# Moving four input loads from the sync queue to ScalarE's queue, with new instruction orders on five engines

## The chip, the cores and the metric

The kernel runs on one core of one Trainium2 chip. The metric is device microseconds of one execution, taken as the median over several executions. Five engines work side by side, each through its own list of instructions, and wait for one another with semaphores: TensorE (PE; its weight loads are the row PEld), VectorE (DVE), ScalarE (ACT), GpSimd (POOL) and SyncE (SP). Here SP only issues DMAs.

## What is computed

One gated cross-attention layer and one gated feed-forward layer, each with quantised inputs. `x` is (4, 256, 256), the context (4, 256, 256), the three weights 256 x 1024 in one or the other direction.

```python
x = x + tanh(g_xattn[0]) * xattn(layernorm(x), ctx_2048)
x = x + tanh(g_ffn[0]) * ffn(layernorm(x), w_gate, w_up, w_down, ln_weight)

def xattn(x, weight):              # fp8 quantisation, scales per 1x128 and per 128x128
    return einsum('emk,enk->emn', quant_dequant_act_1x128(x), quant_dequant_weight_128x128(weight))

def ffn(x, w_gate, w_up, w_down, ln_weight):   # 8-bit activations, ternary weights
    h = silu(bit_linear(x, w_gate)) * bit_linear(x, w_up)
    return bit_linear(rms_norm(h, ln_weight), w_down)
```

The ternary weights need the mean of the absolute values of each whole weight; the fp8 step of the context needs a maximum over 128 x 128 blocks.

## The kernel before

The 1024 rows of `x` are 8 tiles of 128 rows, two tiles ("a pair") for each of the 4 batches. The first half of tiles (0 to 3) and of the context (batches 0 and 1) goes through the attention's quantisation first, the second half follows. The steps, with the names of the helper functions:

- Load: SP issues x tile 0 (`load_x_tile`, L313), pair 1 (`load_x(1)`, L310, tiles 2 and 3), context half 0 (`load_ctx`, L316), the two gate scalars (`load_gates`, L329 and L330), pairs 2 and 3, context half 1, then the weights (L320, L323, L326) and `lnw` (L342). ScalarE issues x tile 1 (L574) ahead of its table load (L575).
- x quantisation, first half: `x_stats` (DVE, L774) and `x_aggr` (L778) give mean and variance, `centre_x` subtracts the mean (ACT L583, one tile each on DVE L782 and POOL L382), `x_amaxes` (DVE L788) takes block maxima over four tiles, `root_1` (POOL) the root, `scale_x` (POOL L389) multiplies, and `halve_x` (ACT L595), `small_x` and `low_x` (DVE) split the result into three fp8 parts, which `turn_x` (PE L1148) transposes; `move_x` (ACT L619) copies them out. `x_gains` (POOL L413) keeps the scales for later.
- Context quantisation: `ctx_amax` (DVE L836), `turn_ctx_max` (PE L1134), `ctx_column_max` (DVE L843), `ctx_diagonal` (ACT L589), `spread_ctx_max` (PE L1138), `ctx_clip` and `ctx_invert` (DVE L848, L854), `scale_ctx` (POOL L398), three parts, `turn_ctx` (PE L1148, into ps_u), `move_ctx` (ACT L623).
- Weights: `abs_sum` (ACT L608), `weight_sum` (PE L1144), `weight_scale` and `weight_invert` (DVE), `round_weights`, `ternary`, `turn_weights` (PE L1201), `move_weights` (ACT L627 or DVE L882).
- Attention: `attn` (PE L1184), `add_attn` (DVE L894, L900; tiles 6 and 7 partly on ACT and POOL), then layer norm and 8-bit quantisation of the result: `x1_stats`, `x1_aggr`, `centre_x1` (POOL L452), `row_amax2` (DVE L920), `root_2` (POOL L446, L448), `row_max2` (DVE L927), `row_invert2`, `quant_2` (ACT L653), `turn_q2`, `move_q2` (DVE L939).
- Feed-forward, tile by tile: `gate` and `up` (PE L1227), the silu `gate` (ACT L667), `gated` (DVE L948), `square_sum` (ACT L675), `weigh_h` (POOL L479, DVE L956), `h_amax` (DVE L960), `root_3` (POOL), `row_max3` and `row_invert3` (DVE L966, L972), `quant_3`, `turn_q3` (PE L1256), `move_q3` (ACT L691), `down` (PE L1278, L1279), `residual` (DVE L985), and the stores by SP (L346, L349).

No planner sets the order: every engine's list is the sequence of calls at the end of its block, written out by hand, and each helper waits for the semaphores of what it reads. So a call that stands earlier in one engine's list holds up all calls behind it until its own semaphore has come.

Of the kernel before, what the change touches and what calls it, by code (L numbers as in the profile page):

```python
# [8 lines left out]
F32 = mybir.dt.float32  # L9
# [30 lines left out]
def flamingo_gated_block(  # L40
# [13 lines left out]
    J = S // P  # L54
# [15 lines left out]
    with ExitStack() as stack:  # L70
# [236 lines left out]
        @block.sync  # L307
        def _(sp):
            def load_x(b):
                sp.dma_start(x_sb[:, b * J:(b + 1) * J, :], x_v[:, b]).then_inc(d_x[b], 16)  # L310

            def load_x_tile(j):
                sp.dma_start(x_sb[:, j, :], x_v[:, 0, j]).then_inc(d_x[0], 16)  # L313

            def load_ctx(i):
                sp.dma_start(ctx_sb[:, i * HB * K:(i + 1) * HB * K, :].rearrange("p (b n) d -> p b n d", n=K),  # L316
                             ctx_v[:, i * HB:(i + 1) * HB]).then_inc(d_ctx[i], 16)

# [24 lines left out]
            for b in range(B - 1):  # L343
                for t in range(J * b, J * (b + 1)):
                    wait_y(sp, t)
                sp.dma_start(out_v[:, b], y[:, J * b:J * (b + 1), :]).then_inc(s_out, 16)  # L346
            for j in range(J):
                wait_y(sp, T - J + j)
                sp.dma_start(out_v[:, B - 1, j], y[:, T - J + j, :]).then_inc(s_out, 16)  # L349
            sp.wait_ge(s_out, 16 * (B - 1 + J))  # L350

        @block.gpsimd
        def _(pool):
# [169 lines left out]
            centre_x1(0)  # L523
            ctx_gain(1)
            x_gains(1)
            weight_unit(UP)
            attn_gain(2)
            weight_unit(DOWN)
            root_2(0)
            attn_gain(3)  # L530
# [3 lines left out]
            ternary(DOWN)  # L534
            row_scales(1)
            quant_2(1)
# [6 lines left out]
            weigh_h(1)  # L543
            root_2(3)
            centre_x1(7)
            root_3(1)
            weigh_h(2)
            weigh_h(3)
            row_scales(3)
            down_gains(0)  # L550
            root_3(2)
            down_gains(1)
            root_3(3)
            quant_3(1)
            root_3(4)
            weigh_h(5)
# [16 lines left out]
        def _(act):  # L573
            act.dma_start(x_sb[:, 1, :], x_v[:, 0, 1]).then_inc(d_x_second, 16)  # L574
            act.preload_act_table(ACT.Silu)  # L575

# [122 lines left out]
            centre_x(0)  # L699
# [3 lines left out]
            halve_x(0)  # L703
            centre_x(4)
            gates_tanh()
            centre_x(5)
            abs_sum(GATE)
            move_x(0)
            centre_x(6)
            abs_sum(UP)  # L710
            ctx_diagonal(1)
            move_ctx(0)
            abs_sum(DOWN)
            round_weights(UP)
            move_weights(0)
            halve_ctx(1)
            halve_x(1)
            centre_x1(1)
            move_weights(2)
            move_weights(3)  # L720
# [7 lines left out]
            centre_x1(4)  # L728
            part_attn(7)
            centre_x1(5)  # L730
# [3 lines left out]
            quant_2(2)  # L734
            centre_x1(6)
            gate(2)
            move_weights(4)
# [7 lines left out]
            move_down_sums()  # L745
            move_q3(0)
            gate(5)
# [17 lines left out]
            move_q3(7)  # L765

        @block.vector
        def _(dve):
# [212 lines left out]

            def residual(t):
# [19 lines left out]
            x_stats(5)  # L1002
            x_aggr(4)
            ctx_column_max(0)
            small_x(0)
            x_aggr(5)
            x_stats(6)
            ctx_clip(0)
            x_aggr(6)
            ctx_invert(0)  # L1010
            low_x(0)
            ctx_amax(1)
            x_stats(7)
            halve_ctx(0)
            small_ctx(0)
            low_ctx(0)
            weight_scale(GATE)
            x_aggr(7)
            weight_invert(GATE)
            ctx_column_max(1)  # L1020
            round_weights(GATE)
            x_amaxes(1)
            ternary(GATE)
            weight_scale(UP)
            x_max(1)
            weight_invert(UP)
            x_invert(1)
            ctx_clip(1)
            add_attn(0)
            ctx_invert(1)  # L1030
            add_attn(1)
            x1_stats(0)
            move_weights(1)
            x1_aggr(0)
            weight_scale(DOWN)
            ternary(UP)
            x1_stats(1)
            small_ctx(1)
            weight_invert(DOWN)
            x1_aggr(1)  # L1040
            low_ctx(1)
            small_x(1)
            low_x(1)
            row_amax2(0)
            add_attn(2)
            row_max2(0)
            x1_stats(2)
            row_invert2(0)
            x1_aggr(2)
# [15 lines left out]
            row_amax2(2)  # L1065
            x1_stats(6)
            row_max2(2)
            add_attn(7)
            row_invert2(2)
            x1_aggr(6)  # L1070
            x1_stats(7)
            gated(1)
            h_amax(0)
            x1_aggr(7)
            gated(2)
            row_max3(0)
            move_q2(2)
            row_invert3(0)
            h_amax(1)
            row_amax2(3)  # L1080
            row_max3(1)
            row_max2(3)
            gated(3)
            row_invert3(1)
            row_invert2(3)
            move_weights(5)
            h_amax(2)
            gated(4)
            h_amax(3)
            row_max3(2)  # L1090
            move_q2(3)
            row_invert3(2)
            gated(5)
            row_max3(3)
            weigh_h(4)
            row_invert3(3)
# [19 lines left out]
            residual(5)  # L1116
            residual(6)
# [3 lines left out]
        def _(pe):  # L1121
# [162 lines left out]
            turn_x(0)  # L1284
            weight_sum(GATE)
            turn_ctx_max(1)
# [3 lines left out]
            attn(0)  # L1290
            attn(1)
            turn_weights(0)
            turn_weights(1)
            weight_sum(DOWN)
            attn(2)
            attn(3)
            turn_weights(2)
# [8 lines left out]
            up(0)  # L1306
            attn(7)
            turn_q2(1)
            gate(1)
            up(1)  # L1310
            gate(2)
            turn_weights(4)
            up(2)
            turn_q2(2)
# [3 lines left out]
            turn_weights(5)  # L1318
# [46 lines left out]
```

## Time and profile before

| | us |
|---|---|
| median of 3 runs | 74.30 (74.30 to 74.58) |
| the profiled execution | 74.58 |
| its span, first to last instruction | 72.8 |
| outside the span | 1.78 |

The trace belongs to one execution of 74.58 us, 0.28 us above the median. Times below are microseconds from the start of its span. An engine's row with square brackets says how long the engine sat idle before the row and who ended that.

### The profile page before, as it was taken

To read this page: it belongs to the slowest core of one execution; us is meant where nothing else is said; L and a number is where in the kernel's file an instruction comes from. 1 tells how busy PE (TensorE), PEld (TensorE's weight loads), DVE (VectorE), ACT (ScalarE), POOL (GpSimd) and SP (SyncE) were. 2 spreads that over 40 slices of the span, in tenths; PEclk is the share of its full clock that TensorE was granted. 3 is DMA by queue.
4 is the path that set the end of the run, shared out by engine and by line. 5 is a ranking of instruction groups with operands and counts; after the bars stand their busy time and mean duration, and the time that the engine had idled before them with its cause. 6 is when DMAs were issued, how large, how long until landed. Compare 5 with 4: busy or idle time off the path is not lost.

```text
span 72.8 us, 1386 instructions
## 1 busy us (share of the span) xinstructions
PE 49.1 (67%) x400; PEld 33.7 (46%) x400; DVE 62.0 (85%) x155; ACT 55.3 (76%) x84; POOL 58.7 (81%) x89
## 2 busy tenths in 40 slices
PE   0000248999899555546883896939999996959940
PEld 0000028879786464422230542616564744848920
DVE  0197999889789998989999999899999998997440
ACT  3370075998899999694799999999999999973300
POOL 6816838739899998989999998999999989559900
DMA  0889999999200000000000000000000000000185
GB/s 9 285 253 292 336 365 364 347 401 414 104 0 5 9 0 0 5 0 0 0 0 0 5 0 0 0 0 9 0 0 0 0 0 5 0 0 9 62 334 180
DMA packets 5003, 6.90 MB, mean 95 GB/s; under 512 B 260, under 2 KB 3844, under 8 KB 4996
## 3 DMA queue, kind: packets, MB, share of 16 engines
q1 hardware_dynamic: 4852, 6.69, 27.0%
q10 hardware_dynamic: 144, 0.13, 0.5%
q8 instruction: 3, 0.05, 0.3%
q14 instruction: 4, 0.03, 0.1%
HBM read 5.77 MB, written 1.05 MB: 94 GB/s over the span
## 4 chain that ended last, share of the span: by engine, by line
POOL 29%; PE 17%; issue 15%; DVE 15%; DMA 12%; SPq 4%; ACT 4%; POOLq 0%; DVEq 0%
DMA wg_sb<-in_L_ffn_w_gate_dram 12%; POOL hw L479 5%; DVE amax L960 5%; DVE h L948 4%; PE ps_u L1227 4%; PE ps_d L1278 4%; POOL m L448 3%; ACT w_junk L608 3%; POOL c_v L398 3%; POOL x_v L389 3%; PE ps_x L1278 2%; PE ps_g L1227 2%; POOL x1c L452 2%; PE ps_spare L1256 2%; POOL w_tern L508 2%
## 5 line engine op out<-in xcount | busy, mean ns | idle before, releaser
L479 POOL TENSOR_TENSOR hw<-h,lnw 128x1024 f32<-128x1024 f32 x6 | 14.2, 2364 | 0.3 <-DVE m L966 0.2
L948 DVE SCALAR_TENSOR_TENSOR h<-ps_u,row_scale,silu 128x1024 f32<-128x1024 f32 x8 | 10.2, 1278 | 0.4 <-issue 0.4
L667 ACT ACTIVATE silu<-ps_g,row_scale 128x1024 f32<-128x1024 f32 x8 | 8.9, 1111 | 1.1 <-PE ps_g L1227 1.1
L1227 PE MATMUL ps_u<-wuT,q2T 128*128 128x512 f16 x32 | 8.2, 377 | 2.3 <-DVE h L948 2.1
L960 DVE TENSOR_REDUCE amax<-hw 128x1 f32<-128x1024 f32 x8 | 9.7, 1207 | 0.0
L1227 PE MATMUL ps_g<-wgT,q2T 128*128 128x512 f16 x32 | 8.2, 379 | 1.4 <-ACT silu L667 1.4
L675 ACT ACTIVATE h_sq<-h 128x1025 f16<-128x1025 f32 x8 | 8.5, 1066 | 0.1
L1134 PE MATMUL ps_x<-ident_f,c_pmax 128*32 128x128 f32 x4 | 1.2, 414 | 8.7 <-DVE c_pmax L836 8.7
L1278 PE MATMUL ps_d<-wdT,q3T 128*128 128x256 f16 x48 | 6.2, 272 | 1.0 <-DVE y L985 0.7
L691 ACT ACTIVATE q3T<-ps_spare 128x512 f32<-128x512 f32 x8 | 4.9, 608 | 2.4 <-PE ps_spare L1256 2.4
L774 DVE BATCH_NORM_STATS2 bn<-x_sb 128x6 f32<-128x256 f32 x8 | 3.1, 409 | 3.3 <-DMA x_sb<-in_x_dram 3.3
L398 POOL TENSOR_TENSOR c_v<-ctx_sb,c_inv 128x1024 f32<-128x1024 f32 x2 | 4.1, 2046 | 1.5 <-DVE c_inv L854 1.5
L1256 PE MATMUL ps_spare<-ident,q 128*128 128x128 f16 x64 | 4.9, 219 | 0.6 <-POOL q L497 0.6
L1227 PEld LDWEIGHTS ps_u<-wuT,q2T 128*128 128x128 f16 x32 | 2.6, 96 | 5.9 <-issue 3.9
L1278 PEld LDWEIGHTS ps_d<-wdT,q3T 128*128 128x128 f16 x48 | 4.4, 97 | 2.1 <-issue 1.3
L1227 PEld LDWEIGHTS ps_g<-wgT,q2T 128*128 128x128 f16 x32 | 2.7, 97 | 5.0 <-issue 2.7
L1256 PEld LDWEIGHTS ps_spare<-ident,q 128*128 128x128 f16 x64 | 4.0, 98 | 1.9 <-POOL q L497 1.1
L1201 PE MATMUL ps_spare<-ident,w_tern 128*128 128x128 f16 x48 | 4.2, 250 | 0.8 <-ACT wgT L627 0.8
L389 POOL TENSOR_TENSOR x_v<-xc,x_inv 128x1024 f32<-128x1024 f32 x2 | 3.8, 1900 | 1.1 <-DVE x_inv L802 1.0
L497 POOL TENSOR_SCALAR q<-hw,inv 128x1024 f32<-128x1024 f32 x3 | 3.4, 1117 | 1.6 <-DVE inv L972 1.6
L683 ACT ACTIVATE q<-hw,inv 128x1024 f32<-128x1024 f32 x4 | 4.6, 1154 | 0.0
L1201 PEld LDWEIGHTS ps_spare<-ident,w_tern 128*128 128x128 f16 x48 | 3.8, 114 | 1.8 <-DVE w_tern L877 1.2
(129 smaller groups left out, 156.6 us busy)
## 6 DMA issues: line engine op xcount, KB each, us to landing
ctx_sb<-in_ctx_dram SPq DMA_DIRECT2D x2, 512.0 KB, 5.5
wg_sb<-in_L_ffn_w_gate_dram SPq DMA_DIRECT2D x1, 1024.0 KB, 8.4
wu_sb<-in_L_ffn_w_up_dram SPq DMA_DIRECT2D x1, 1024.0 KB, 10.9
wd_sb<-in_L_ffn_w_down_dram SPq DMA_DIRECT2D x1, 1024.0 KB, 11.7
x_sb<-in_x_dram SPq DMA_DIRECT2D x3, 256.0 KB, 4.6
out_dram<-y SPq DMA_DIRECT2D x3, 256.0 KB, 2.0
lnw<-in_L_ffn_ln_weight_dram SPq DMA_DIRECT2D x1, 512.0 KB, 9.8
out_dram<-y SPq DMA_DIRECT2D x2, 128.0 KB, 2.1
```

What stands on the lines that cost most here:

```text
L389: pool.tensor_tensor(x_v8[:, ts, :].rearrange("p t (k d) -> p t k d", k=K), xc[:, ts, :].rearrange("p t (k d) -> p t k d", k=K), x_inv[:, ...
L398: pool.tensor_tensor(c_v8[:, cs, :].rearrange("p r (k d) -> p r k d", k=K), ctx_sb[:, cs, :].rearrange("p r (k d) -> p r k d", k=K), c_inv ...
L479: pool.tensor_tensor(hw[:, t % HW_BUFS, :], h[:, t % 3, 0:F], lnw[:, :], ALU.mult).then_inc(s_hw[t], 1)
L667: act.activation(silu[:, t % 2, :], ps_g[:, :], ACT.Silu, scale=row_scale[:, t, GATE:GATE + 1]).then_inc(s_silu, 1)
L675: act.activation(h_sq[:, :], h[:, t % 3, :], ACT.Square, scale=Q_UNIT * F**-0.5, accum_out=sumsq[:, t:t + 1]).then_inc(s_sumsq, 1)
L691: act.activation(q3T[:, t % 2].rearrange("p c m -> p (c m)").bitcast(F32), spare[t % 2], ACT.Copy).then_inc(s_q3T[t], 1)
L948: dve.scalar_tensor_tensor(h[:, t % 3, 0:F], ps_u[:, :], row_scale[:, t, UP:UP + 1], silu[:, t % 2, :], ALU.mult, ALU.mult).then_inc(s_h, 1)
L960: dve.tensor_reduce(amax3[:, t:t + 1], hw[:, t % HW_BUFS, :], AX.X, ALU.max, apply_absolute_value=True).then_inc(s_amax3, 1)
L1201: last = pe.transpose(ps_wT[n][:, c * P:(c + 1) * P], src, ident[:, :])
L1227: last = pe.matmul(ps[:, c * BANK:(c + 1) * BANK], q2T[:, (t // J) % 2, t % J, k, :], wT[:, k, c * BANK:(c + 1) * BANK], start=(k == 0), s ...
L1256: last = pe.transpose(ps_q3T[t % 2][:, c * P:(c + 1) * P], low_half(q3[:, t % 2, c * P:(c + 1) * P]), ident[:, :])
L1278: pe.matmul(ps_down[t], q3T[:, t % 2, c, :], wdT[:, c, :], start=(c == 0), stop=False)
```

## The change

Pair 1 of x and both gate scalars are issued by ScalarE: pair 1 between x tile 1 and the table load, the scalars behind the table load. On SP, context half 0 now follows x tile 0 directly, and everything behind it moves up by the four loads that left. `centre_x(0)` goes from ACT to POOL, ahead of `root_1(0)`; `centre_x1(0)` and `centre_x1(1)` change places between POOL and ACT; `move_q3(7)` goes from ACT to a new copy on DVE. All else is order. The core of the diff:

```diff
             load_x_tile(0)
-            load_x(1)
             load_ctx(0)
-            load_gates()
             load_x(2)
...
+            centre_x(0)
             root_1(0)
+            x_gains(0)
             scale_x(0)
-            x_gains(0)
             scale_ctx(0)
-            ctx_gain(0)
             centre_x(7)
             root_1(1)
-            weight_unit(GATE)
+            ctx_gain(0)
             attn_gain(0)
...
             act.dma_start(x_sb[:, 1, :], x_v[:, 0, 1]).then_inc(d_x_second, 16)
+            act.dma_start(x_sb[:, J:2 * J, :], x_v[:, 1]).then_inc(d_x[1], 16)
             act.preload_act_table(ACT.Silu)
+            act.dma_start(gates_row[:, 0:1], g_xattn.unsqueeze(0)).then_inc(d_gates, 16)
+            act.dma_start(gates_row[:, 1:2], g_ffn.unsqueeze(0)).then_inc(d_gates, 16)
...
+            def move_q3(t):
+                dve.wait_ge(s_q3p, t + 1)
+                if t >= 2:
+                    dve.wait_ge(s_dmm, t - 1)
+                dve.tensor_copy(q3T[:, t % 2].rearrange("p c m -> p (c m)").bitcast(F32),
+                                spare[t % 2]).then_inc(s_q3T[t], 1)
...
             residual(5)
+            move_q3(7)
             residual(6)
```

On SP, at the start of the program (rows of before, then of the change), the loads stand in this order:

```order
L313 DMA x_sb<-in_x_dram 128x256
L310 DMA x_sb<-in_x_dram 128x512
L316 DMA ctx_sb<-in_ctx_dram 128x4x256
L329 DMA gates_row<-in_g_xattn_dram 1x1
L330 DMA gates_row<-in_g_ffn_dram 1x1
L310 DMA x_sb<-in_x_dram 128x512 x2
```

```order
L313 DMA x_sb<-in_x_dram 128x256
L316 DMA ctx_sb<-in_ctx_dram 128x4x256
L310 DMA x_sb<-in_x_dram 128x512 x2
L316 DMA ctx_sb<-in_ctx_dram 128x4x256
L320 DMA wg_sb<-in_L_ffn_w_gate_dram 128x8x256
```

The context stands second and pairs 2 and 3 follow it at once; pair 1 and the scalars are gone from this queue.

On ACT, from the table load to the first weight sum (rows of before, then of the change):

```order
L575 ACT_TABLE_LOAD
L583 ACTIVATE xc<-x_sb,mv 128x256 x3
L589 ACTIVATE c_diag<-ident_f,c_cmax 32x8
L595 ACTIVATE x_parts<-x_v8 128x1024
L583 ACTIVATE xc<-x_sb,mv 128x256
L579 ACTIVATE tanh_g<-ps_x 128x2
L583 ACTIVATE xc<-x_sb,mv 128x256
L608 ACTIVATE w_junk,w_abs<-wg_sb 128x2048
```

```order
L571 ACT_TABLE_LOAD
L572 DMA gates_row<-in_g_xattn_dram 1x1
L573 DMA gates_row<-in_g_ffn_dram 1x1
L581 ACTIVATE xc<-x_sb,mv 128x256 x2
L587 ACTIVATE c_diag<-ident_f,c_cmax 32x8
L593 ACTIVATE x_parts<-x_v8 128x1024
L577 ACTIVATE tanh_g<-ps_x 128x2
L581 ACTIVATE xc<-x_sb,mv 128x256 x3
L606 ACTIVATE w_junk,w_abs<-wg_sb 128x2048
```

The tanh of the gates now stands right behind `halve_x(0)`, and three tiles of x are centred between it and the gate weight's sum, where one was.

On DVE, from `gated(1)` to `row_max2(3)` (rows of before, then of the change; `h` is `gated`, `amax3` `h_amax`, `m3` `row_max3`):

```order
L948 SCALAR_TENSOR_TENSOR h<-ps_u,row_scale,silu 128x1024
L960 TENSOR_REDUCE amax3<-hw 128x1
L910 BN_AGGR mv2<-bn2 128x2
L948 SCALAR_TENSOR_TENSOR h<-ps_u,row_scale,silu 128x1024
L966 TENSOR_SCALAR m3<-amax3,m3 128x1
L939 TENSOR_SCALAR q2T<-ps_x 128x512
L972 RECIPROCAL inv3<-m3 128x2
L960 TENSOR_REDUCE amax3<-hw 128x1
L920 TENSOR_REDUCE amax2<-x1c 128x2
L966 TENSOR_SCALAR m3<-amax3,m3 128x1
```

```order
L944 SCALAR_TENSOR_TENSOR h<-ps_u,row_scale,silu 128x1024
L956 TENSOR_REDUCE amax3<-hw 128x1
L906 BN_AGGR mv2<-bn2 128x2
L935 TENSOR_SCALAR q2T<-ps_x 128x512
L962 TENSOR_SCALAR m3<-amax3,m3 128x1
L944 SCALAR_TENSOR_TENSOR h<-ps_u,row_scale,silu 128x1024
L968 RECIPROCAL inv3<-m3 128x2
L956 TENSOR_REDUCE amax3<-hw 128x1
L916 TENSOR_REDUCE amax2<-x1c 128x2
L944 SCALAR_TENSOR_TENSOR h<-ps_u,row_scale,silu 128x1024
L962 TENSOR_SCALAR m3<-amax3,m3 128x1
```

The short steps `move_q2(2)` and `row_max3(0)` now stand ahead of `gated(2)`, and `gated(3)` ahead of the row maxima that it followed.

## Rows read from the trace of the kernel before

**Rows 1.** The page, busy time (share of the span) and instructions of each engine.
```profile
PE 49.1 (67%) x400; PEld 33.7 (46%) x400; DVE 62.0 (85%) x155; ACT 55.3 (76%) x84; POOL 58.7 (81%) x89
```

**Rows 2.** Busy time by stretch: stretch, its length, PE, PEld, DVE, ACT, POOL, clock, DMA.
```profile
3.31:20.32 17.01, 9.75 (x66) 8.27 (x67) 15.27 (x41) 10.70 (x17) 10.85 (x14) 1.00 0.93 313
20.32:66.09 45.77, 35.50 (x299) 22.41 (x298) 43.90 (x107) 42.16 (x65) 42.21 (x55) 1.00 0.01 1
66.09:72.80 6.71, 3.87 (x41) 3.07 (x38) 2.88 (x7) 1.19 (x2) 3.13 (x6) 1.00 0.44 159
```

**Rows 3.** Timeline of DVE, rows after idle time: start, duration, line, tile, [idle <-releaser].
```profile
5.70 1.22 DVE L788 TENSOR_REDUCE x_amax<-xc 128x8 f32<-128x1024 f32 x1 [0.23 <-ACT xc L583]
...
20.32 0.61 DVE L894 SCALAR_TENSOR_TENSOR x<-ps_u,gain,x_sb 128x128 f32<-128x128 f32 x2 [0.73 <-PE ps_u L1184]
...
29.12 0.34 DVE L927 TENSOR_SCALAR m<-amax,m 128x1 f32<-128x1 f32 x2 [0.35 <-POOL m L448]
...
46.13 0.69 DVE L920 TENSOR_REDUCE amax<-x1c 128x2 f32<-128x512 f32 x1 [0.35 <-POOL x1c L452]
...
60.34 1.29 DVE L948 SCALAR_TENSOR_TENSOR h<-ps_u,row_scale,silu 128x1024 f32<-128x1024 f32 x1 [0.39 <-issue]
```

**Rows 4.** DMA issues of x tile 1 (ACTq) and tile 0 (SPq): size, us to landing.
```profile
x_sb<-in_x_dram ACTq DMA_DIRECT2D x1, 128.0 KB, 2.8
x_sb<-in_x_dram SPq DMA_DIRECT2D x1, 128.0 KB, 2.6
```

**Rows 5.** Line L310, the three pair loads from SP: issue to landing.
```profile
DMA to landing us min/median/max: 2.9/4.6/4.9
```

**Rows 6.** Timeline of the start: issue of pair 1, first statistics that read it, ACT's centrings.
```profile
1.15 0.42 SPq L310 DMA_DIRECT2D x_sb<-in_x_dram  x1
...
4.07 0.41 DVE L774 BATCH_NORM_STATS2 bn<-x_sb 128x6 f32<-128x256 f32 x1
...
4.18 1.31 ACT L583 ACTIVATE xc<-x_sb,mv 128x256 f32<-128x256 f32 x3 [1.76 <-DVE mv L778]
```

**Rows 7.** Stretches of the load, columns as in rows 2; last two: DMA share, GB/s.
```profile
2.50:3.50 1.00, 0.00 (x0) 0.00 (x0) 0.19 (x1) 0.00 (x0) 1.00 (x6) 1.00 1.06 381
3.50:4.50 1.00, 0.00 (x0) 0.00 (x0) 1.00 (x6) 0.32 (x1) 0.05 (x1) 1.00 0.72 192
```

**Rows 8.** Timeline from 9 to 16: `x_gains`, `abs_sum(GATE)`, `low_ctx(0)` (L829), PE up to `turn_ctx(0)`.
```profile
9.49 0.21 POOL L413 TENSOR_TENSOR x_gain<-x_m,x_inv 128x8 f32<-128x8 f32 x1
...
12.62 1.91 ACT L608 ACTIVATE w_junk<-wg_sb 128x2048 f16<-128x2048 f32 x1 [0.53 <-DMA wg_sb<-in_L_ffn_w_gate_dram]
...
14.68 0.59 PE L1144 MATMUL ps_d<-w_abs,ones 128*128 128x1 f32 x2 [0.20 <-ACT w_junk L608]
...
14.62 0.68 DVE L829 TENSOR_SCALAR c_parts<-c_parts 128x1024 fp8e4<-128x1024 fp8e4 x1
...
15.19 0.63 PE L1134 MATMUL ps_x<-ident_f,c_pmax 128*32 128x128 f32 x2
...
15.76 2.74 PE L1148 MATMUL ps_u<-ident,c_parts 128*128 128x128 f16 x24
```

**Rows 9.** Timeline of POOL: `scale_ctx(1)`, and the root that `row_max2(0)` waits for.
```profile
21.70 1.90 POOL L398 TENSOR_TENSOR c_v<-ctx_sb,c_inv 128x1024 f32<-128x1024 f32 x1
...
28.37 0.71 POOL L448 TENSOR_TENSOR m<-ve,half 128x2 f32<-128x2 f32 x1
```

**Rows 10.** Timeline from 41 to 46: silu of tile 2, `move_weights(4)`, `centre_x1(7)`.
```profile
41.27 1.09 ACT L667 ACTIVATE silu<-ps_g,row_scale 128x1024 f32<-128x1024 f32 x1
...
42.26 1.01 ACT L627 ACTIVATE wdT<-ps_spare 128x1024 f16<-128x1024 f16 x1
...
45.55 0.48 POOL L452 TENSOR_SCALAR x1c<-x,mv 128x256 f32<-128x256 f32 x1
```

**Rows 11.** Timeline of the end: `down(6)` and `move_q3(7)`.
```profile
67.84 1.03 PE L1278 MATMUL ps_d<-wdT,q3T 128*128 128x256 f16 x8
...
68.01 0.60 ACT L691 ACTIVATE q3T<-ps_spare 128x512 f32<-128x512 f32 x1 [0.98 <-PE ps_spare L1256]
```

More of the change, by code:

```diff
@@ L522, in _ @@
             attn_gain(1)
-            centre_x1(0)
+            weight_unit(GATE)
+            weight_unit(UP)
             ctx_gain(1)
             x_gains(1)
-            weight_unit(UP)
+            weight_unit(DOWN)
             attn_gain(2)
-            weight_unit(DOWN)
+            attn_gain(3)
+            centre_x1(1)
             root_2(0)
-            attn_gain(3)
             round_weights(DOWN)
@@ L703, in _ @@
             halve_x(0)
+            gates_tanh()
             centre_x(4)
-            gates_tanh()
             centre_x(5)
+            centre_x(6)
             abs_sum(GATE)
             move_x(0)
-            centre_x(6)
+            ctx_diagonal(1)
             abs_sum(UP)
-            ctx_diagonal(1)
             move_ctx(0)
-            abs_sum(DOWN)
             round_weights(UP)
             move_weights(0)
+            abs_sum(DOWN)
             halve_ctx(1)
             halve_x(1)
-            centre_x1(1)
             move_weights(2)
+            centre_x1(0)
             move_weights(3)
@@ L728, in _ @@
             centre_x1(4)
+            centre_x1(5)
             part_attn(7)
-            centre_x1(5)
             move_q2(1)
@@ L734, in _ @@
             quant_2(2)
+            move_weights(4)
+            gate(2)
             centre_x1(6)
-            gate(2)
-            move_weights(4)
             square_sum(1)
@@ L1002, in _ @@
             x_stats(5)
+            ctx_column_max(0)
             x_aggr(4)
-            ctx_column_max(0)
             small_x(0)
-            x_aggr(5)
             x_stats(6)
             ctx_clip(0)
-            x_aggr(6)
+            x_aggr(5)
             ctx_invert(0)
             low_x(0)
+            x_stats(7)
+            x_aggr(6)
             ctx_amax(1)
-            x_stats(7)
             halve_ctx(0)
             small_ctx(0)
+            x_aggr(7)
             low_ctx(0)
+            ctx_column_max(1)
+            x_amaxes(1)
             weight_scale(GATE)
-            x_aggr(7)
             weight_invert(GATE)
-            ctx_column_max(1)
+            x_max(1)
             round_weights(GATE)
-            x_amaxes(1)
-            ternary(GATE)
             weight_scale(UP)
-            x_max(1)
             weight_invert(UP)
             x_invert(1)
+            ternary(GATE)
+            add_attn(0)
             ctx_clip(1)
-            add_attn(0)
+            x1_stats(0)
             ctx_invert(1)
+            ternary(UP)
             add_attn(1)
-            x1_stats(0)
+            x1_aggr(0)
             move_weights(1)
-            x1_aggr(0)
-            weight_scale(DOWN)
-            ternary(UP)
             x1_stats(1)
             small_ctx(1)
+            weight_scale(DOWN)
+            x1_aggr(1)
             weight_invert(DOWN)
-            x1_aggr(1)
             low_ctx(1)
@@ L1043, in _ @@
             low_x(1)
+            add_attn(2)
             row_amax2(0)
-            add_attn(2)
+            x1_stats(2)
             row_max2(0)
-            x1_stats(2)
+            x1_aggr(2)
             row_invert2(0)
-            x1_aggr(2)
             add_attn(3)
@@ L1065, in _ @@
             row_amax2(2)
+            add_attn(7)
+            row_max2(2)
             x1_stats(6)
-            row_max2(2)
-            add_attn(7)
             row_invert2(2)
+            x1_stats(7)
             x1_aggr(6)
-            x1_stats(7)
             gated(1)
@@ L1074, in _ @@
             x1_aggr(7)
+            move_q2(2)
+            row_max3(0)
             gated(2)
-            row_max3(0)
-            move_q2(2)
             row_invert3(0)
@@ L1080, in _ @@
             row_amax2(3)
+            gated(3)
             row_max3(1)
             row_max2(3)
-            gated(3)
+            move_weights(5)
+            row_invert2(3)
+            h_amax(2)
             row_invert3(1)
-            row_invert2(3)
-            move_weights(5)
-            h_amax(2)
             gated(4)
-            h_amax(3)
             row_max3(2)
             move_q2(3)
+            h_amax(3)
             row_invert3(2)
+            row_max3(3)
             gated(5)
-            row_max3(3)
+            row_invert3(3)
             weigh_h(4)
-            row_invert3(3)
             residual(0)
@@ L1284, in _ @@
             turn_x(0)
+            turn_ctx_max(1)
             weight_sum(GATE)
-            turn_ctx_max(1)
             turn_ctx(0)
@@ L1290, in _ @@
             attn(0)
+            turn_weights(0)
             attn(1)
[L1292 removed]
+            attn(2)
             turn_weights(1)
+            turn_weights(2)
+            attn(3)
             weight_sum(DOWN)
[L1295 to L1297 removed]
             turn_weights(3)
```

37 lines of the change are left out of this document (16 added, 21 removed).

## The prediction

> **What bounds the kernel now.** I read the busy times by engine first [rows 1]: no engine is free enough to be ignored, and VectorE (DVE) is the fullest, 62.0 of 72.8 us. Then the same by stretch [rows 2], cut where DVE's waits change their character. From 3.31 to 20.32 DVE is busy 15.27 of 17.01 us and waits in between; the DMA engines are busy 93% of that stretch, so the loads run as fast as they can be moved. From 20.32 to 66.09 DVE is busy 43.90 of 45.77 us, ScalarE (ACT) 42.16 and POOL 42.21. The last stretch, 6.71 us, is a chain of PE, ACT and DVE. So there are two rules for pricing. Up to 20.32 the time is a chain: loads, x statistics, block maxima, context maxima, transposes, first attention. A step counts if the next engine waits for it. Behind 20.32 DVE's work is the time, and an order can gain only what DVE's waits cost. The whole sum there is 45.77 - 43.90 = 1.87 us, and the longest rows with a wait [rows 3] are 0.35 (for POOL's root), 0.35 (for POOL's centring) and 0.39 (no engine is named). An order cannot be worth much more than that, and it can cost as much, because ACT and POOL have less than 4 us of slack over the 45.77.
>
> The sum is made against the profiled execution: 72.8 us of span and 1.78 around it, 74.58. That is 0.28 above the median of 74.30, so the same difference is put on the median at the end. A measurement of this kernel can tell a change from no change from about 0.5% on, 0.37 us.
>
> **The loads.** Pair 1 was issued on the sync queue at 1.15 [rows 6] and landed 2.9 us later (the shortest of the three, [rows 5]), at 4.05. The statistics that read it began at 4.07 [rows 6] with no idle time ahead of them: there is no slack at all, and everything up to 20.32 hangs on them. In the new kernel ScalarE issues the pair right behind x tile 1, at about the same moment, so nothing is won in its start. What changes is its company: on the sync queue it was ahead of the context, now the context's 512 KB follow x tile 0 there and run beside it. Tile 0 on one queue and tile 1 on the other, issued together, landed after 2.6 and 2.8 us [rows 4]: two queues do run side by side, neither first. At 381 GB/s (2.5 to 3.5, [rows 7]) the pair's 256 KB take 0.67 us alone. Bounds for its delay: 0, if the context starts slowly, since the stretch behind it moved only 192 GB/s (3.5 to 4.5, [rows 7]) and two queues may fill it; and 0.67, if the two share byte for byte. Nothing here excludes either, and I take the middle, **+0.34**.
>
> The rows speak for a second queue: 381 GB/s while both had work, 192 when the sync queue was alone. The Trainium skill says otherwise ("DMA: Bandwidth & Descriptors", section "Issuing engines are not separate DMA queues"): DMAs of all issuing engines run on the same 16 DMA engines and interleave, and a second issuer saves only the issue time. By the rows alone this term would be 0 and the sum 0.34 less; by the rule it is between 0.34 and 0.67.
>
> The context itself gains nothing: `ctx_amax(0)` stands behind `x_invert(0)` on DVE in both orders. The other loads are issued earlier by the four that left SP, but the DMA engines were 93% busy [rows 2], and the one wait on a weight, 0.53 us ahead of `abs_sum(GATE)` [rows 8], disappears for another reason (below). Gain 0. The three issues that ACT takes over, 0.42 us each by the row of pair 1 [rows 6], fit into the 1.76 us in which ACT idled ahead of its first centring [rows 6]: cost 0; without that cover 1.26. Moving `centre_x(0)` to POOL costs 0, since POOL idles there, and gains 0: ACT's last centring waits for the third mean, not for ACT. DVE's wait of 0.23 (the first of [rows 3]) stays.
>
> **3.3 to 20.3, the orders.** `x_gains` (0.21 us, [rows 8]) now stands ahead of `scale_x(0)` on POOL. It delays `low_ctx(0)`, which ended at 14.62 + 0.68 = 15.30 [rows 8], to 15.51 at most. But `turn_ctx(0)` started only at 15.76, because PE first did `weight_sum(GATE)` (14.68, 0.59 us) and `turn_ctx_max(1)` (0.63) [rows 8]. The second is now ahead of the first and done early. The first comes later: two more tiles are centred on ACT ahead of `abs_sum(GATE)`, 2 x 1.31 / 3 = 0.87 us [rows 6], less the 0.53 of idle time there [rows 8], so 0.34. `weight_sum(GATE)` then runs from 15.02 to 15.61, and `turn_ctx(0)` starts at about 15.65. Term **-0.1**; bounds -0.46 (only `low_ctx` counts) and +0.2 (`x_gains` counts fully). `ternary(GATE)` moves behind the second weight's scale, but DVE waited 0.73 us for the first attention there (the second of [rows 3]), which covers it.
>
> **20.3 to 33.** `ctx_invert(1)` now stands behind `ctx_clip(1)` and one `x1_stats`, so `scale_ctx(1)` (21.70, [rows 9]) starts about 0.41 us later, the price of one such statistics step [rows 6], and POOL's root (28.37, [rows 9]) with it. DVE pulls one statistics step of 0.41 ahead of its wait for that root (the third of [rows 3]), so the two nearly cancel; POOL also has `weight_unit(GATE)` there now. Term **+0.1**; bounds -0.35 (the wait goes) and +0.41.
>
> **33 to 66.** `move_weights(4)` (1.01 us) stands ahead of the silu of tile 2, which was at 41.27 [rows 10], and `gated(2)` waits for that silu. DVE does `move_q2(2)` and `row_max3(0)` in the meantime, and ACT's sum is unchanged: **+0.15**, bounds 0 and 1.01. `centre_x1(7)` stands ahead of `root_2(3)` on POOL now (it was at 45.55, [rows 10]), so DVE's wait of 0.35 for it (the fourth of [rows 3]) should go: **-0.3**, bounds -0.35 and 0. The wait of 0.39 at 60.34 (the last of [rows 3]) names no engine; I leave it, **0**, bounds -0.39 and 0.
>
> **The end.** ACT copied the last transpose from 68.01 to 68.61, after idling for it, while PE was in `down(6)` until 68.87 [rows 11]. The copy on DVE is covered in the same way, and `residual(6)` behind it waits for `down(6)` anyway: **0**, bounds 0 and +0.2 (if DVE's copy outlasts the cover of 0.26).
>
> **Sum:** 0.34 - 0.1 + 0.1 + 0.15 - 0.3 = +0.19 us. Span 73.0, execution 74.77; on the median 74.49, so **74.5 us**, no change that can be told.
>
> **The rivals.**
> 1. Slower: pair 1 and the context share byte for byte. The pair lands at 4.72, the x statistics start 0.67 late, and the chain hands that on to the first attention at 20.32: 74.30 + 0.19 + 0.33 = 74.8. It decides from a landing later than about 4.57 (a term of 0.52). For it: no slack at 4.07, and equal landing of two equal loads on two queues [rows 4]. Against it: the pair goes in runs of 2 KB and the context in runs of 1 KB, which may favour the pair, and the slow start of the context [rows 7].
> 2. Faster: the two queues together move more, the pair is not delayed (-0.15 in all), and the new orders also remove DVE's wait at 29.12, so that term is -0.35 and not +0.1: 74.30 - 0.60 = 73.7; with the wait at 60.34 gone too, 73.3. For it: 381 against 192 GB/s [rows 7], and three waits of DVE that an order could fill. Against it: POOL's path to the root gets longer.
> 3. The moved loads do nothing: the pair lands as before, the context's head start has no taker, and the orders cancel: 74.30 - 0.15, about 74.2. In the numbers this is also no change.
>
> **How the numbers follow.** Forecast (pair late by a part, orders cancelling) 0.26, rival 3 0.12: no change 0.38. Rival 1, 0.36, since the loss sits on a chain without slack and one step could reach it alone. Rival 2, 0.26, since it needs two things at once. No change is 73.93 to 74.67. The range reaches down to rival 2 with some of the second wait, 73.5, and up past rival 1 with half of the upper bounds of the 20-to-33 term and the silu term (0.15 and 0.4 us, not both), 75.2. All lower bounds together would give 72.8 us, all upper ones 76.8; so many at once are left out.
>
> **What would show it.** In the new profile: the pair's landing from ACT's queue (4.05 as before, 4.4 by the forecast, 4.7 by rival 1) and the start of DVE's third statistics row; the start of `turn_ctx(0)` against 15.76 plus that delay; the start of the first `add_attn` against 20.32; DVE's idle rows at the root of `root_2(0)`, at `row_amax2(3)` (should be none) and ahead of the last `gated`; DVE's busy time per stretch behind the first attention. The prediction is wrong if the first attention is not within 0.1 to 0.6 us later, or if DVE's idle sum behind it differs from 1.87 by over half a microsecond.

## The result: slower by 0.9%

The changed kernel takes 75.25 us, the median of 6 runs (75.15 to 75.63); the kernel before takes 74.31 beside it (6 runs, 74.21 to 74.58). The ratio is 1.0089 with a 95% interval of 1.0049 to 1.0129. The forecast of no change (73.93 to 74.67) missed, and 75.25 lies just above the range of 73.5 to 75.2; the ratio times the 74.30 of the time before gives 74.96, inside it. Every ratio here leaves out executions that took over 1.5% more than the fastest of the same kernel. The profiled execution of the change took 75.57 us, 73.8 of it span, 0.32 above the median; the trace of before, 74.58.

First the busy times by engine and the stretches, as in [rows 1] and [rows 2]; the third stretch is longer by the 1.0 us that the span has gained, and the fourth row is the second stretch once more, from the new time of the first attention:

```profile
PE 48.0 (65%) x400; PEld 32.1 (44%) x400; DVE 63.0 (85%) x156; ACT 54.0 (73%) x82; POOL 58.5 (79%) x90
```

```profile
3.31:20.32 17.01, 7.69 (x62) 6.28 (x62) 14.32 (x37) 9.31 (x15) 8.86 (x13) 1.00 0.91 314
20.32:66.09 45.77, 35.40 (x289) 21.91 (x290) 44.40 (x112) 42.85 (x65) 43.00 (x54) 0.96 0.01 2
66.09:73.80 7.71, 4.88 (x51) 3.96 (x49) 4.21 (x9) 0.60 (x1) 4.13 (x8) 1.00 0.38 136
...
21.16:66.93 45.77, 35.86 (x296) 22.54 (x297) 44.30 (x109) 42.35 (x65) 43.54 (x55) 0.96 0.01 2
```

The loss is in the first stretch: DVE works 14.32 us of it and worked 15.27 [rows 2]. Behind the first attention it is as full as before: 44.30 of 45.77, against 43.90. The timeline of the change shows where the first stretch went. These are the two issues at 1.16 and DVE's row of each step that [rows 3] showed:

```profile
1.16 0.46 ACTq L570 DMA_DIRECT2D x_sb<-in_x_dram  x1
1.16 0.42 SPq L316 DMA_DIRECT2D ctx_sb<-in_ctx_dram  x1
...
5.64 0.43 DVE L770 BATCH_NORM_STATS2 bn<-x_sb 128x6 f32<-128x256 f32 x1 [1.52 <-DMA x_sb<-in_x_dram]
...
7.29 1.22 DVE L784 TENSOR_REDUCE x_amax<-xc 128x8 f32<-128x1024 f32 x1 [0.23 <-ACT xc L581]
...
21.16 0.59 DVE L890 SCALAR_TENSOR_TENSOR x<-ps_u,gain,x_sb 128x128 f32<-128x128 f32 x2
...
29.67 0.69 DVE L916 TENSOR_REDUCE amax<-x1c 128x2 f32<-128x512 f32 x1 [0.29 <-POOL x1c L446]
...
46.98 0.68 DVE L916 TENSOR_REDUCE amax<-x1c 128x2 f32<-128x512 f32 x1
...
61.33 1.28 DVE L944 SCALAR_TENSOR_TENSOR h<-ps_u,row_scale,silu 128x1024 f32<-128x1024 f32 x1 [0.39 <-issue]
...
71.00 0.48 DVE L988 SCALAR_TENSOR_TENSOR y<-ps_x,down_gain,x 128x256 f32<-128x256 f32 x1 [0.50 <-PE ps_x L1283]
```

The first bracket is the whole case. DVE had no idle time ahead of its third statistics row at 4.07 [rows 6]; now it idles 1.52 us there, for the DMA of pair 1, and starts 1.57 later. Going down the list, the maxima are 1.59 later (7.29 against 5.70), the first attention 0.84 (21.16 against 20.32), the last `gated` 0.99 (61.33 against 60.34), the last residual 1.00 (it ran at 70.00 before). Of what entered at 5.64, 0.75 us went between the maxima and the first attention, where DVE's wait of 0.73 [rows 3] is gone; the rest is still there at the end, and a little more. The loads of the change, by size and time to landing:

```profile
ctx_sb<-in_ctx_dram SPq DMA_DIRECT2D x2, 512.0 KB, 5.5
x_sb<-in_x_dram SPq DMA_DIRECT2D x2, 256.0 KB, 5.2
x_sb<-in_x_dram ACTq DMA_DIRECT2D x1, 256.0 KB, 4.5
x_sb<-in_x_dram ACTq DMA_DIRECT2D x1, 128.0 KB, 2.7
```

Pair 1 is the third row: 4.5 us, where it took 2.9 on the sync queue [rows 5]. The DMA engines did move a little more:

```profile
2.50:3.50 1.00, 0.00 (x0) 0.00 (x0) 0.22 (x1) 0.43 (x1) 1.00 (x6) 1.00 0.98 341
3.50:4.50 1.00, 0.00 (x0) 0.00 (x0) 0.61 (x3) 0.00 (x0) 0.22 (x2) 1.00 1.03 316
```

341 and 316 GB/s stand where [rows 7] had 381 and 192. More bytes were moved in the two microseconds than in that execution, but DVE's bytes came later. That the second queue raised the rate is not shown: e12 below, with pair 1 on the sync queue again, moved 398 and 378.

### The profile page after: what moved, and what is told of

Same layout as the page of the kernel before. It is cut to its first block, busy times and chain, and to the rows that moved or that the text cites. A ratio compares the mean times of both kernels' runs of the same rounds, so it can differ in the third digit from the quotient of the medians.

```text
span 73.8 us, 1386 instructions
## 1 busy us (share of the span) xinstructions
PE 48.0 (65%) x400; PEld 32.1 (44%) x400; DVE 63.0 (85%) x156; ACT 54.0 (73%) x82; POOL 58.5 (79%) x90
## 4 chain that ended last, share of the span: by engine, by line
DVE 45%; PE 16%; issue 15%; POOL 12%; DMA 6%; ACT 1%; DVEq 1%; ACTq 1%; POOLq 0%
DVE h L944 7%; DVE amax L956 6%; DMA x_sb<-in_x_dram 6%; DVE x L896 4%; PE ps_u L1231 4%; PE ps_d L1282 4%; DVE x_amax L784 3%; POOL c_v L392 3%; DVE x L890 3%; PE ps_spare L1260 3%; PE ps_x L1282 2%; DVE bn L902 2%; POOL m L442 2%; DVE w_tern L873 2%; DVE w_int L857 2%
## 5 line engine op out<-in xcount | busy, mean ns | idle before, releaser
L473 POOL TENSOR_TENSOR hw<-h,lnw 128x1024 f32<-128x1024 f32 x6 | 13.4, 2239 | 0.0
L689 ACT ACTIVATE q3T<-ps_spare 128x512 f32<-128x512 f32 x7 | 4.1, 599 | 1.5 <-PE ps_spare L1260 1.5
L1205 PE MATMUL ps_spare<-ident,w_tern 128*128 128x128 f16 x48 | 3.7, 219 | 1.8 <-DVE x L896 0.8
L483 POOL TENSOR_SCALAR down_gain<-m,inv,w_unit 128x1 f32<-128x1 f32 x8 | 4.7, 586 | 0.0
L581 ACT ACTIVATE xc<-x_sb,mv 128x256 f32<-128x256 f32 x5 | 2.2, 499 | 3.3 <-DVE mv L774 3.3
```

Of the source, the lines that this page charges most:

```text
L473: pool.tensor_tensor(hw[:, t % HW_BUFS, :], h[:, t % 3, 0:F], lnw[:, :], ALU.mult).then_inc(s_hw[t], 1)
L483: pool.tensor_scalar(down_gain[:, t:t + 1], m3[:, t, 0:1], inv3[:, t, 1:2], w_unit[:, DOWN:DOWN + 1], ALU.mult, ALU.mult).then_inc(s_dgain, 1)
L689: act.activation(q3T[:, t % 2].rearrange("p c m -> p (c m)").bitcast(F32), spare[t % 2], ACT.Copy).then_inc(s_q3T[t], 1)
```

## The experiments

Theory A: the late pair is the loss, and the orders give a little. Theory B: the new orders cost it. First the two halves of the change apart.

**e1: the orders alone.** The loads go back to the sync queue.

```diff
 load_x_tile(0)
+load_x(1)
 load_ctx(0)
+load_gates()
...
-            act.dma_start(x_sb[:, J:2 * J, :], x_v[:, 1]).then_inc(d_x[1], 16)
...
-            act.dma_start(gates_row[:, 0:1], g_xattn.unsqueeze(0)).then_inc(d_gates, 16)
-            act.dma_start(gates_row[:, 1:2], g_ffn.unsqueeze(0)).then_inc(d_gates, 16)
```

> The changed kernel's orders with all four loads back on the sync queue. Theory A (the late pair is what costs; pair 1 landed at 5.62 from ACT's queue, 1.57 us later than before, and its delay is handed on nearly whole): the pair lands at 4.0 to 4.1 again, the third statistics row starts at about 4.1, and the time falls by 1.0 to 1.6 us from 75.25 to 73.7 to 74.3, at or under before. Theory B (the orders cost, and the delay is mostly absorbed by TensorE's faster transposes at 17.1): the pair lands early, but the time stays at 74.8 to 75.3.

Measured: 74.41 us, a little over what theory A expected, ratio 0.9969 (0.9932 to 1.0006). Rows of its timeline:

```profile
4.12 0.43 DVE L773 BATCH_NORM_STATS2 bn<-x_sb 128x6 f32<-128x256 f32 x1
...
19.63 0.60 DVE L893 SCALAR_TENSOR_TENSOR x<-ps_u,gain,x_sb 128x128 f32<-128x128 f32 x2
...
59.84 1.28 DVE L947 SCALAR_TENSOR_TENSOR h<-ps_u,row_scale,silu 128x1024 f32<-128x1024 f32 x1 [0.39 <-issue]
...
69.50 0.48 DVE L991 SCALAR_TENSOR_TENSOR y<-ps_x,down_gain,x 128x256 f32<-128x256 f32 x1 [0.50 <-PE ps_x L1286]
```

This is the best comparison of the study, since every order is that of the change. The change is later by 1.52 at the statistics (5.64 against 4.12), by 1.53 at the first attention, 1.49 at the last `gated` and 1.50 at the last residual. Between these two executions nothing of the delay is absorbed. They differ by as much in time (75.57 and 74.07); over all runs the ratios differ by 0.0120, 0.9 us, because this execution of e1 is its fastest and that of the change is above its median. Other executions with an early pair lose some of its lead elsewhere: e3 below has its third statistics row at 3.98, but reaches the first attention only at 20.38, where its `turn_ctx(0)` took 2.72 us and e1's 1.50.

**e2: the loads alone**, with the orders of before (pair 1 and the gates on ScalarE, the four calls taken from SP).

> The orders of before with only the loads moved to ScalarE. Theory A: the pair lands at about 5.6 and the time is 75.3 to 75.9, before plus 1.0 to 1.6. Theory B: the loads alone cost under 0.4 us, 74.3 to 74.7.

Measured: 75.37 us, ratio 1.0099 (1.0065 to 1.0134). The pair lands 4.3 us after its issue, and DVE's third statistics row is

```profile
5.51 0.43 DVE L771 BATCH_NORM_STATS2 bn<-x_sb 128x6 f32<-128x256 f32 x1 [1.39 <-DMA x_sb<-in_x_dram]
```

The loads by themselves bring the whole loss, as far as the intervals can tell. Theory B falls.

**e3 and e12: the change with pair 1 back on the sync queue**, only the gates left on ScalarE. e12 is the same kernel once more.

```diff
 load_x_tile(0)
+load_x(1)
 load_ctx(0)
...
-            act.dma_start(x_sb[:, J:2 * J, :], x_v[:, 1]).then_inc(d_x[1], 16)
```

> The changed kernel with pair 1 back on the sync queue between x tile 0 and the context, both gate scalars still issued by ScalarE. Theory A: like the run with all loads undone, within 0.2 us, pair landing at 4.0 to 4.1. If the scalars' issue on ACT costs by itself, this one is slower than that run by over 0.2 us.

> The change with pair 1 back on the sync queue ahead of the context and the gates left on ScalarE, once more, to see whether its gain holds. If the orders gain by themselves once the pair is early, the ratio is 0.990 to 0.998 again and the pair lands 2.8 to 3.0 us after its issue. If the first gain was chance, the interval holds 1.000 in its middle.

Measured: e3 74.34 us, ratio 0.9939 (0.9905 to 0.9973), third statistics row at 3.98; e12 74.26, ratio 0.9979 (0.9945 to 1.0013), row at 4.29. The pair lands after 2.8 and 3.1 us. The gates on ScalarE cost nothing that can be told (e1 had 0.9969). The first gain may be partly chance: the second interval holds 1.000. The two together say that this version is at most a few tenths of a per cent faster than before, and over 1% faster than the change.

**Why the pair is late.** Is it ScalarE's queue as such, or the company of the context? e4 holds the context back until the pair has landed (SP waits), e5 lets half of it, 256 KB, run beside the pair and holds back the other half.

e4:

```diff
 load_x_tile(0)
+sp.wait_ge(d_x[1], 16)
 load_ctx(0)
```

e5:

```diff
 load_x_tile(0)
-load_ctx(0)
+            sp.dma_start(ctx_sb[:, 0:K, :], ctx_v[:, 0]).then_inc(d_ctx[0], 16)
+            sp.wait_ge(d_x[1], 16)
+            sp.dma_start(ctx_sb[:, K:2 * K, :], ctx_v[:, 1]).then_inc(d_ctx[0], 16)
```

> The changed kernel in which the sync queue waits until pair 1 has landed before it issues context half 0: the pair has no company but x tile 0 and tile 1. If sharing with the context is what delays the pair, it lands at about 4.0 to 4.2 from ScalarE's queue; if ScalarE's queue itself is slow for a second load, it lands at 5 or later all the same. The time is no verdict, as the context and all loads behind it start 2.5 us or more later: 75.5 to 77.

> The changed kernel with the context half split into its two batches of 256 KB: the first is issued behind x tile 0 as now, the second only when pair 1 has landed. So pair 1 has half the company. It landed 3.0 us after its issue with no context beside it and 4.5 with 512 KB. If the context's bytes are served ahead of the pair or beside it in proportion, it lands after 3.6 to 3.9 us. If any context load on the other queue costs the whole delay, whatever its size, it lands after 4.3 to 4.6. The time is no verdict, since later loads start late: 75 to 76.5.

Of e4, then of e5, the issue of pair 1 with its time to landing:

```profile
x_sb<-in_x_dram ACTq DMA_DIRECT2D x1, 256.0 KB, 3.0
```

```profile
x_sb<-in_x_dram ACTq DMA_DIRECT2D x1, 256.0 KB, 3.9
```

Without company ScalarE's queue brings the pair in 3.0 us, as the sync queue does. Beside 0, 256 and 512 KB of context it takes 3.0, 3.9 and 4.5. At the 341 GB/s of the change, 256 KB take 0.77 us and 512 KB 1.54: in these three traces the pair lands later by about the time of all the bytes that were issued beside it. The size of the delay is not fixed, though: the same loads gave 4.3 us in e2, and 4.1 in e7, which comes below. (As kernels both are worse, 75.93 and 77.36 in one run each, since the context is late; e5 is also slower than was expected of it.)

The trace also records each transfer of a DMA engine (a packet) with its queue. The context did not go ahead of the pair as a whole: both were moved at once. This is the change from 3.5 to 4.5 us, packets, MB and share of the 16 engines, ScalarE's queue (q10) first and then the sync queue (q1):

```profile
q10 hardware_dynamic: 93, 0.18, 65.1%
q1 hardware_dynamic: 129, 0.13, 38.3%
```

The pair's 128 packets of 2 KB ran from 3.12 to 5.15; alone in e4 they ran from 2.67 to 3.79. Half of them were done when 270 of the context's 512 packets of 1 KB were, the last when 484 were. So the pair began later, and the larger load took the larger part of the transfers while both ran.

**Who goes first?** e9 issues the gates on SP between x tile 0 and the context, so that the context is issued 0.66 us behind the pair; e10 lets ScalarE issue pair 1 ahead of x tile 1; e11 exchanges the two loads between the queues.

e9:

```diff
 load_x_tile(0)
+            sp.dma_start(gates_row[:, 0:1], g_xattn.unsqueeze(0)).then_inc(d_gates, 16)
+            sp.dma_start(gates_row[:, 1:2], g_ffn.unsqueeze(0)).then_inc(d_gates, 16)
 load_ctx(0)
```

e10:

```diff
-            act.dma_start(x_sb[:, 1, :], x_v[:, 0, 1]).then_inc(d_x_second, 16)
             act.dma_start(x_sb[:, J:2 * J, :], x_v[:, 1]).then_inc(d_x[1], 16)
+            act.dma_start(x_sb[:, 1, :], x_v[:, 0, 1]).then_inc(d_x_second, 16)
```

e11:

```diff
 load_x_tile(0)
-load_ctx(0)
+load_x(1)
...
-            act.dma_start(x_sb[:, J:2 * J, :], x_v[:, 1]).then_inc(d_x[1], 16)
+            act.dma_start(ctx_sb[:, 0:HB * K, :].rearrange("p (b n) d -> p b n d", n=K),
+                          ctx_v[:, 0:HB]).then_inc(d_ctx[0], 16)
```

> The change, but the two gate scalars go back to the sync queue, between x tile 0 and context half 0. Nothing else is moved. So pair 1 is issued by ScalarE at about 1.16 as in the change, and the context only some 0.4 to 0.7 us behind it. Theory 1, the two loads share whatever the order of their issues: the pair lands 4.2 to 4.5 us after its issue and DVE's third statistics row starts at 5.4 to 5.7. Theory 2, what is issued first is moved first and the change lost because both were issued at the same moment: the pair lands 2.9 to 3.4 us after its issue and the row starts at 4.1 to 4.6.

> The change, but ScalarE issues pair 1 ahead of x tile 1, so the pair is issued at about 0.72 and the context at 1.15 as in the change. Theory 1 (sharing): pair 1 still runs beside the context and lands 3.9 to 4.5 us after its issue, at 4.6 to 5.2; x tile 1 stands behind it and lands late too. Theory 2 (issued first is moved first): the pair lands 2.8 to 3.3 us after its issue, at 3.5 to 4.0, and only tile 1 is late.

> The change, but with the two loads exchanged: pair 1 on the sync queue behind x tile 0, the context half 0 on ScalarE's queue behind x tile 1. Both are still issued at about the same moment. Theory 1, the size or shape of the load decides (the context's 512 KB take the larger part of the transfers wherever it is queued): the pair lands 4.1 to 4.5 us after its issue again, DVE's third statistics row starts at 5.3 to 5.7, and the time is that of the change, ratio to before 1.005 to 1.014. Theory 2, ScalarE's queue gets the smaller part: the pair lands 2.9 to 3.3 us after its issue, at about 4.1 to 4.4, and the time is that of the pair on the sync queue, ratio 0.993 to 1.000.

e9, the issues of the pair and of the context, the row of the statistics, and the first step on the context:

```profile
1.15 0.46 ACTq L572 DMA_DIRECT2D x_sb<-in_x_dram  x1
...
1.81 0.40 SPq L316 DMA_DIRECT2D ctx_sb<-in_ctx_dram  x1
...
4.29 0.43 DVE L770 BATCH_NORM_STATS2 bn<-x_sb 128x6 f32<-128x256 f32 x1
...
8.03 1.22 DVE L832 TENSOR_REDUCE c_pmax<-ctx_sb 128x8 f32<-128x1024 f32 x1 [0.33 <-DMA ctx_sb<-in_ctx_dram]
```

The pair is early again (3.1 us), on ScalarE's queue and with all 512 KB of the context behind it: a lead of 0.66 us is enough. By the packets the pair ran from 2.91 to 3.85 and the context began at 3.78. Nothing is won by it in this one execution, 75.14 us: now the context lands late (8.03 less 1.81, 6.2 us) and DVE waits for that. In e10 the pair lands after 3.3 us, at about 4.0, and x tile 1 takes its place as the late one. Its issue, and the row that waits for it:

```profile
x_sb<-in_x_dram ACTq DMA_DIRECT2D x1, 128.0 KB, 4.3
```

```profile
5.45 0.43 DVE L770 BATCH_NORM_STATS2 bn<-x_sb 128x6 f32<-128x256 f32 x1 [1.19 <-DMA x_sb<-in_x_dram]
```

So tile 1 took 4.3 us, where it took 2.8 with x tile 0 alone [rows 4]. This run does not separate its two hindrances: the context was issued at the same moment, and the pair's 256 KB stood ahead of it on its own queue until 3.63. x tile 0, too, landed after 3.1 us, against 2.3 to 2.9 in the other traces: it was issued on SP at the same moment as the pair on ScalarE, and both were moved at once, 62 packets of 1 KB and 59 of 2 KB from 2.5 to 3.0. e10's one run took 75.87 us. e11 has the two loads of the change at the same moment, on exchanged queues:

```profile
x_sb<-in_x_dram SPq DMA_DIRECT2D x3, 256.0 KB, 4.8
ctx_sb<-in_ctx_dram ACTq DMA_DIRECT2D x1, 512.0 KB, 4.6
```

```profile
4.31 0.43 DVE L771 BATCH_NORM_STATS2 bn<-x_sb 128x6 f32<-128x256 f32 x1
```

The first row's 4.8 is the median of three pairs; pair 1 is the shortest, 3.1 us. The time is 74.32 us, ratio 0.9962 (0.9934 to 0.9990). Nothing but the two queues is exchanged against the change, and 1.3% is back. The context is no later for it: it lands at 1.18 + 4.6 = 5.78, in the change at 1.16 + 4.8 = 5.96 (the shorter of its two halves). The size and shape of the loads do not decide; the numbers are those of theory 2 of e11. By the packets the context, now on ScalarE's queue, did not get a smaller part but waited: its first packet is at 3.50, and the pair ran from 2.85 to 3.86. Two readings stay open: that the sync queue is favoured when both issue together, or that hundredths decide (in e11 the pair's issue starts at 1.14 and the context's at 1.18; in the change both start at 1.16, and the context's ends first, at 1.58 against 1.62). e9 shows that the sync queue does not overtake a load that has a lead, and e10, where tile 0 and the pair were moved side by side, that it does not always go first.

**e6, e7, e8: TensorE's pace.** `turn_ctx(0)` takes from 1.50 to 2.74 us in these traces, and `turn_x(0)` 2.72 in all of them. The three kernels give TensorE 66 extra matmuls whose results nobody reads, in e3, in the change and in before.

```diff
+            def warm(n, ps=ps_spare):
+                for _ in range(n):
+                    pe.matmul(ps[:, 0:P], ident[:, :], ident[:, :], start=True, stop=True)
+
+            warm(40)
...
+            warm(10, ps_g)
```

> The kernel with pair 1 on the sync queue and the scalars on ScalarE, plus 66 small matmuls on TensorE whose results nobody reads: 50 ahead of the first 24 transposes, 6 ahead of the second weight sum, 10 ahead of the second context transposes. Theory A with the clock as a second cause: all four blocks of 24 transposes take about 1.5 us and none 2.7, the first attention comes 0.5 to 1.2 us earlier, and the time falls below 74.1, to 73.1 to 73.9; the spread between executions shrinks. If the transposes' pace is not on the path, or the extra matmuls cost as much as they give: 74.2 to 74.8.

> The changed kernel with the same extra matmuls. Theory A: with TensorE's pace alike in both, the late pair costs its delay nearly whole, so this one is slower than the run with pair 1 on the sync queue and the same matmuls by 1.2 to 1.6 us. Theory B (the delay was mostly hidden, and what the pair on ScalarE cost was TensorE at its lower clock): slower by under 0.6 us.

> The kernel before with the same extra matmuls. If the new orders are worth something by themselves, this one is slower than the run with pair 1 on the sync queue and the same matmuls by 0.2 to 0.8 us; if their gain was only TensorE's clock, both are within 0.2 us. Against the kernel before without the matmuls: faster by 0.3 to 1.2 us if the pace of the transposes is on the path.

Measured: ratios 0.9975 (0.9919 to 1.0031), 1.0124 (1.0067 to 1.0182) and 0.9976 (0.9931 to 1.0022). The extra matmuls gained nothing that can be told and the runs spread more (e6: 73.86 to 76.22, the median of all twelve 75.48, so most executions were slower for them). `turn_x(0)` still takes 2.72 us in e6, and the granted clock fell to half in other slices of the span:

```profile
PEclk9999995599985557999999999999999999999999
```

The expectation of a gain missed. e8 was to show whether the orders are worth something at an equal pace of TensorE: with the extra work, before's orders (0.9976) and the change's with an early pair (0.9975) are alike, which speaks against it, as far as runs that spread so can. What remains of these runs is that the change loses against e3 by 0.015 with the extra work (1.0124 less 0.9975) as without it (1.0089 less 0.9939).

## Where the prediction failed and where it held, point by point

**The failed step is the size of the pair's delay.** It was put at +0.34 us, with +0.67 as the upper end (0.69, if a KB is 1024 bytes). The trace shows +1.57 against before, +1.52 against e1, +1.33 against e11 (5.64 against 4.31), and e2 with the same loads +1.44 against before (5.51). The timed runs price it at 0.9 us (the change less e1: 0.0120 of 74.3) or 0.7 (e2: 0.0099). The upper bound failed with it. It was worked out from byte-for-byte sharing, in which a pair of 256 KB ends when 256 KB of the other load have gone. The sharing itself is there, but not byte for byte: in the change the pair ended when 484 of the context's 512 KB had gone. The rows behind the bound were the two tiles that land after 2.6 and 2.8 us [rows 4]. They were read as "neither first", but they could hardly show it: with two loads of one size the later one lands at the same time whether it shares or waits for the whole other one, and the earlier one would lead by only 0.38 us (an estimate: 128 KB at 341 GB/s).

By the prediction's own sign of being wrong, a first attention not within 0.1 to 0.6 us later, it failed: 0.84 later. That the two traces end only 1.00 apart is luck: `turn_ctx(0)` happened to take 2.74 us in the trace of before and 1.50 in that of the change, and 0.73 us of the delay went there (below).

**Rival 1 was right in kind** and gave 74.8. Its condition, a landing later than 4.57, is met: 1.16 + 4.5, about 5.6. Its price of 0.67 was the bound that failed.

**Where row and rule were weighed**, 381 against 192 GB/s spoke for two queues. The rows were one execution's: in the same second microsecond e1, with all the same loads on the same queues as before, moved 220 GB/s, and e3 and e12, one kernel, 246 and 378. So 192 was not what one queue is limited to, and throughput was the wrong witness for one load's landing. The rule of the Trainium skill ("DMA: Bandwidth & Descriptors", "Issuing engines are not separate DMA queues") is borne out by e4, e5 and the change: 3.0, 3.9 and 4.5 us with 0, 256 and 512 KB beside the pair, and packets of both queues were moved side by side. Another section of that page of the Trainium skill, "Queues, rings and completion order", has each DMA engine take turns between queues, a packet at a time. An estimate by that alone, if both queues' turns are of one size: the pair would wait for as many bytes of context as it has itself, 0.77 us, and land after 3.8. The 4.1 to 4.5 of the three traces with these loads are later than that; the measurement decides.

**The chain hands the delay on whole.** This step held between the change and e1 with their equal transposes: 1.52, 1.53, 1.49 and 1.50 down the timeline. Over all runs the 0.7 to 0.9 us are only about half of that: the delay itself differs (landings after 4.1 to 4.5 us), and some executions with an early pair lose its lead elsewhere, as e3's did. How much is due to either is not shown.

**3.3 to 20.3, the orders: -0.1.** From the third statistics row to the first attention before took 16.25 us (4.07 to 20.32), the change 15.52 (5.64 to 21.16): -0.73, beyond the bound of -0.46. But most of this is TensorE's pace in one execution and no gain of the orders: `turn_ctx(0)` took 2.74 us in the trace of before [rows 8] and 1.50 here. The last transposes that the way to the attention waited for, and what stood ahead of `move_ctx(0)` on ACT, in the change:

```profile
17.10 1.50 PE L1152 MATMUL ps_u<-ident,c_parts 128*128 128x128 f16 x24
...
17.38 1.89 ACT L606 ACTIVATE w_junk<-wu_sb 128x2048 f16<-128x2048 f32 x1
...
19.28 1.00 ACT L621 ACTIVATE cqT<-ps_u 128x1024 f16<-128x1024 f32 x1
```

The transposes end at 18.60, but ACT is in `abs_sum(UP)` until 19.27 and copies only then. With the same orders and 2.72 us for the transposes, e3 took 16.40 (3.98 to 20.38); with before's orders and 1.77, e2 took 15.42. `turn_ctx(0)`, whose start the prediction names, began 11.46 us behind the statistics row in the change and 11.69 before, but 11.39 in e2 (16.90 against 5.51). At equal pace the orders of the change are not shorter here, by these comparisons of one execution each.

**20.3 to 60.3: +0.1, +0.15, -0.3, 0.** From the first attention to the last `gated` before took 40.02 us, the change 40.17, e1 40.21, e11 40.23: +0.15 to +0.21, where the sum of the terms was -0.05. But e2, with before's orders, took 40.31, so executions differ by as much. The wait for the root at 29.12 went, as the lower bound had it, and a wait of 0.29 for a centring on POOL (29.67) took its place. The wait of 0.35 for the centring at 46.13 [rows 3] went as predicted (46.98 has no bracket), the silu behind `move_weights(4)` made no wait, and the 0.39 at 60.34 stayed, now at 61.33. DVE's idle time over 45.77 us fell from 1.87 to 1.47, within the half microsecond named. But DVE spends 0.40 more in work in the same stretch, so waits that went did not become time.

**The end: 0.** The last residual is 1.00 later and the last `gated` 0.99: the copy on DVE cost nothing.

**The sum.** The timed runs give the orders with an early pair 0.9969, 0.9939, 0.9979 and 0.9962 (e1, e3, e12, e11), on the mean 0.4% or 0.28 us, against -0.15 in the prediction; the intervals of e3 and e11 exclude 1, the others do not, and the traces show no one place for the gain. With 0.7 to 0.9 for the pair the sum is +0.4 to +0.6, and the ratio of the change says 0.0089 x 74.3 = +0.66 (0.36 to 0.96 by its interval).

## What to carry to other kernels

A load on a second queue is not free company: before moving the load that the first engine waits for, look at what will be issued at the same moment on the other queue, and let the upper end of its price be the time of all bytes of that, not of an equal share. Give the small load that is needed first a lead, and let the large one that nobody waits for yet take the second queue (e11), or leave both in order; here these two came out alike (0.9962, and 0.9939 to 0.9979). A higher rate of the DMA engines says nothing about when a given load lands.

## What the runs showed of the hardware

- Of two loads issued within 0.04 us, 512 KB on the sync queue and 256 KB on ScalarE's, the 256 KB landed late: after 4.5, 4.3 and 4.1 us (the change, e2, e7), and after 3.9 beside 256 KB, against 3.0 alone. Both loads were moved at once. With the queues exchanged, the 256 KB on the sync queue landed after 3.1, and the 512 KB on ScalarE's had their first packet only 0.65 us after it had its own (3.50 against 2.85). A lead of 0.66 us on ScalarE's queue gave 3.1 as well.
- The same loads do not always move alike. The shorter of the context's two landings was 5.8 us in e3 and 4.6 in e12, the same kernel, and from 3.5 to 4.5 us the DMA engines moved 246 and 378 GB/s.
- Transposes of one shape (24 of 128 x 128) took from 1.50 to 2.74 us. In the change the stretch of `turn_ctx(1)` shows the granted clock at its lower level, 0.50 (1.2 GHz), while `turn_x(0)` took as long in a stretch that shows 1.00 (2.4 GHz). These are the stretches of `turn_x(0)`, then `turn_ctx(0)`, then `turn_ctx(1)`, columns as in [rows 2]:

```profile
13.35:16.07 2.72, 2.72 (x25) 2.52 (x26) 2.45 (x5) 2.72 (x4) 1.61 (x1) 1.00 1.06 396
17.10:18.60 1.50, 1.50 (x25) 1.32 (x24) 1.21 (x3) 1.50 (x3) 1.33 (x3) 1.00 0.44 172
27.39:30.11 2.72, 2.72 (x26) 2.72 (x27) 2.43 (x7) 2.19 (x3) 2.44 (x8) 0.50 0.01 3
```

  Why the first of them was slow at a granted 1.00 stays open.
